# Turning the new states of a gated graph network by DMA instead of on TensorE

## What was changed

The transposes on TensorE and ScalarE's copies out of the banks are gone for the steps. The sync engine's queue issues four DMA transposes for each quarter, once both parts of its new state are in HT, straight into HN, and a semaphore for each quarter tells TensorE of them. Banks 6 and 7 no longer hold transposes, so the first halves of the next step's sums for them are run early: bank 6 ahead of the last `hg`, bank 7 behind it. The sums of the other banks follow in pieces, and those of 4 and 5 wait for the tanh that reads these banks.

```diff
--- before.py
+++ after.py
@@ -226,8 +226,8 @@
         rz_deg, h_deg = sem("rz_deg"), sem("h_deg")
         rz_mm, rz_act, st_r, rs_f, rs_hi, rs_lo, h_mm, h_act = (sem(n) for n in (
             "rz_mm", "rz_act", "st_r", "rs_f", "rs_hi", "rs_lo", "h_mm", "h_act"))
-        new_f, new_hi, new_lo, back_mm, back_cp = (sem(n) for n in (
-            "new_f", "new_hi", "new_lo", "back_mm", "back_cp"))
+        new_f, new_hi, new_lo = (sem(n) for n in ("new_f", "new_hi", "new_lo"))
+        back_in = [sem(f"back_in{c}") for c in range(NC)]
         o1_mm, o1_act, o1_hi, o1_lo, o2_mm, o2_x, o2_out, row_in, bo_hi, bo_lo = (sem(n) for n in (
             "o1_mm", "o1_act", "o1_hi", "o1_lo", "o2_mm", "o2_x", "o2_out", "row_in", "bo_hi", "bo_lo"))
 
@@ -322,6 +322,15 @@
             sp.dma_start(b_row[0:1, 0:D], w["l3_o2b"].rearrange("(a n) -> a n", a=1)).then_inc(row_in, 16)
             sp.wait_ge(x_out, 16)
             sp.dma_start(XF, x_dram.rearrange(rows, p=P)).then_inc(x_back, 16)
+            for step in range(STEPS - 1):
+                for c in range(NC):
+
+                    sp.wait_ge(new_hi, step * (K * NC) + K * (c + 1))
+                    sp.wait_ge(new_lo, step * (K * NC) + K * (c + 1))
+                    for s in range(2):
+                        for k in range(K):
+                            sp.dma_start_transpose(HN[:, 4 * c:4 * c + 4, s, k * P:(k + 1) * P],
+                                                   HT[:, s, k, c * CH:(c + 1) * CH]).then_inc(back_in[c], 16)
             out_v = out.rearrange(rows, p=P)
             for t in range(T // 2):
                 sp.wait_ge(o2_x, 2 * t + 2)
@@ -718,45 +727,25 @@
                                        start=False, stop=(k == K - 1 and a == 1))
                 return mm
 
+            def part(step, n, t0, t1):
+
+                for c in range(t0 // 4, t1 // 4):
+                    pe.wait_ge(back_in[c], step * (2 * K * 16))
+                    sum_part(AT, n, 4 * c, 4 * c + 4, q_mm[0])
+
             def step_sums(step):
-
-                def part(n, t0, t1):
-                    sum_part(AT, n, t0, t1, q_mm[0])
-
-
-                for n in range(3):
+                part(step, 7, 0, TH)
+                for n in range(4):
                     pe.wait_ge(rz_act, step * (4 * NC) - K * 2 + n + 1)
-                    pe.wait_ge(back_cp, step * (2 * NC) - 4)
-                    part(n, 0, T // 2)
-                back(step - 1, NC - 2)
-                pe.wait_ge(rz_act, step * (4 * NC))
-                part(3, 0, T // 2)
-                for n in range(4):
-                    pe.wait_ge(back_cp, step * (2 * NC) - 2)
-                    part(n, T // 2, T - 4)
-                back(step - 1, NC - 1)
-                for n in range(4):
-                    pe.wait_ge(back_cp, step * (2 * NC))
-                    part(n, T - 4, T)
-                for n in range(4, K * NC):
-                    part(n, 0, T)
-
-            def back(step, c):
-                for q in range(2):
-                    if c == 0:
-                        pe.wait_ge(q_lo[0], step * (K * NC) + 6 + q + 1)
-                    else:
-                        pe.wait_ge(back_cp, step * (2 * NC) + 2 * (c - 1) + q + 1)
-                    pe.wait_ge(new_hi, step * (K * NC) + K * (c + 1))
-                    pe.wait_ge(new_lo, step * (K * NC) + K * (c + 1))
-                    for i in range(2):
-                        t = 4 * c + 2 * q + i
-                        for s in range(2):
-                            for k in range(K):
-                                mm = t_.transpose(
-                                    PS16[6 + q][:, i * 2 * D + s * D + k * P:i * 2 * D + s * D + (k + 1) * P],
-                                    HT[:, s, k, t * P:(t + 1) * P], ident[:, :])
-                    mm.then_inc(back_mm, 1)
+                    part(step, n, 0, TH)
+                for t in (TH, T - 4):
+                    for n in range(4):
+                        part(step, n, t, t + 4)
+                for n in (4, 5):
+                    pe.wait_ge(h_act, step * (K * NC) - K + n - 4 + 1)
+                    part(step, n, 0, T)
+                for n in (6, 7):
+                    part(step, n, TH, T)
 
             def step_gates(step, last):
                 def rz(c):
@@ -786,12 +775,10 @@
                 hg(0)
                 rz(2)
                 hg(1)
-                if not last:
-                    back(step, 0)
                 rz(3)
                 hg(2)
                 if not last:
-                    back(step, 1)
+                    part(step + 1, 6, 0, TH)
                 hg(3)
 
             first_sums(AT, 3, q_mm[0])
@@ -1014,13 +1001,6 @@
                         a_.activation(HT[:, 0, k2, c * CH:(c + 1) * CH], HG[:, k2, :], ACT.Copy)\
                             .then_inc(new_hi, 1)
 
-                def back_out(c):
-                    for q in range(2):
-                        act.wait_ge(back_mm, step * (2 * NC) + 2 * c + q + 1)
-                        t = 4 * c + 2 * q
-                        a_.activation(HN[:, t:t + 2].rearrange("p t s d -> p (t s d)"), PS16[6 + q], ACT.Copy)\
-                            .then_inc(back_cp, 1)
-
                 gates(0)
                 rs_high(0)
                 gates(1)
@@ -1031,20 +1011,12 @@
                 rs_high(2)
                 tanh(1)
                 new_high(1)
-                if not last:
-                    back_out(0)
                 gates(3)
                 rs_high(3)
                 tanh(2)
                 new_high(2)
-                if not last:
-                    back_out(1)
                 tanh(3)
-                if not last:
-                    back_out(2)
                 new_high(3)
-                if not last:
-                    back_out(3)
 
             def sums_scalar(step):
                 for n in range(K * NC):
```

## What the kernel has to compute

```python
state = prop_state
for _ in range(5):
    s_in  = state @ in_W.T + in_b
    s_out = state @ out_W.T + out_b
    a_in, a_out = Af @ s_in, AfT @ s_out        # Af: 2048 x 2048, symmetric, 0 or 1
    a = concatenate([a_in, a_out, state])
    r = sigmoid(a @ r_W.T + r_b)
    z = sigmoid(a @ z_W.T + z_b)
    joined = concatenate([a_in, a_out, r * state])
    h_hat = tanh(joined @ h_W.T + h_b)
    state = (1.0 - z) * state + z * h_hat
out = tanh(state @ o1_W.T + o1_b) @ o2_W.T + o2_b
```

## Baseline

| what | value |
|---|---|
| median of 3 runs | 1154.4 us (1153.01 to 1156.4) |
| span of the profiled execution | 1154.0 us |
| TensorE matmul busy | 1066.6 us, 92% |
| VectorE busy | 662.2 us, 57% |
| ScalarE busy | 510.7 us, 44% |
| of the chain that ended last, on TensorE | 74% |

### Profiler output for the unedited kernel

How to read it: one execution, slowest core, us unless ns; L and a number is a source line. 1 busy time by engine, 2 the same in 40 slices (tenths; PEclk the granted TensorE clock), 3 DMA queues, 4 the chain that set the end, 5 groups by cost and what they waited for, 6 DMA issues and landing times.

```text
span 1154.0 us, 18329 instructions
## 1 busy us (share of the span) xinstructions
PE 1066.6 (92%) x7781; PEld 628.3 (54%) x7781; DVE 662.2 (57%) x1163; ACT 510.7 (44%) x688; POOL 57.9 (5%) x83
## 2 busy tenths in 40 slices
PE   3879988999699999889999999999999999999988
PEld 2429878898445954644444444444444444444435
DVE  5698999889840640681377117721584147612784
ACT  5459688989550450361234213521342124321433
POOL 4022110000000000530000000000000000000000
PEclk9999999999899999999999999999999999999999
DMA  8900010001210000021000000000000000000002
GB/s 149 151 13 38 39 38 38 38 39 57 55 38 1 29 5 1 1 97 50 1 1 1 1 1 1 1 1 1 1 1 1 1 1 1 1 1 1 1 0 73
DMA packets 19992, 27.85 MB, mean 24 GB/s; under 512 B 3012, under 2 KB 16840, under 8 KB 18888
## 3 DMA queue, kind: packets, MB, share of 16 engines
q1 hardware_dynamic: 16840, 22.50, 5.7%
q0 software_dynamic: 2304, 4.20, 3.7%
q10 hardware_dynamic: 768, 0.00, 0.0%
HBM read 35.01 MB, written 4.26 MB: 34 GB/s over the span
## 4 chain that ended last, share of the span: by engine, by line
PE 74%; DVE 10%; issue 3%; ACT 3%; DVEq 0%; ACTq 0%
PE ps L480 33%; PE ps L717 13%; PE ps L713 13%; PE ps L526 5%; PE ps L624 4%; DVE arena L1225 3%; PE ps L610 3%; DVE arena L1211 2%; DVE arena L1154 1%; ACT arena L1021 1%; PE ps L813 1%; PE ps L659 1%; PE ps L756 1%; PE ps L456 1%; DVE arena L1195 1%
## 5 line engine op out<-in xcount | busy, mean ns | idle before, releaser
L480 PE MATMUL ps<-arena 128*128 128x512 fp8e4 x1792 | 393.1, 380 | 11.2 <-ACT arena L1021 11.2
L480 PEld LDWEIGHTS ps<-arena 128*128 128x128 f16 x1792 | 173.9, 98 | 218.1 <-issue 8.0
L518 DVE SCALAR_TENSOR_TENSOR arena<-ps,arena 128x512 f16<-128x512 f32 x56 | 38.6, 691 | 260.3 <-ACT arena L512 257.8
L892 ACT ACTIVATE arena<-arena 128x2048 fp8e4<-128x2048 f32 x96 | 183.4, 1988 | 3.3 <-PE ps L624 3.3
L713 PE MATMUL ps<-arena 128*128 128x512 f16 x720 | 175.0, 379 | 0.0
L717 PE MATMUL ps<-arena 128*128 128x512 f16 x720 | 175.0, 379 | 0.0
L624 PE MATMUL ps<-arena 128*128 128x132 f16 x2048 | 131.2, 225 | 18.4 <-DVE arena L1154 11.6
L624 PEld LDWEIGHTS ps<-arena 128*128 128x128 fp8e4 x2048 | 123.5, 100 | 22.7 <-DVE arena L1225 8.9
L512 ACT ACTIVATE arena<-ps 128x512 f16<-128x512 f32 x56 | 33.4, 597 | 224.9 <-PE ps L480 224.8
L1392 DVE SCALAR_TENSOR_TENSOR ps<-degb,vcol,ps 128x512 f32<-128x512 f16 x120 | 88.6, 751 | 56.5 <-PE ps L717 56.5
L717 PEld LDWEIGHTS ps<-arena 128*128 128x128 f16 x720 | 70.5, 98 | 84.9
(11 more groups left out here) (139 smaller groups left out, 906.0 us busy)
## 6 DMA issues: line engine op xcount, KB each, us to landing
arena<-source_scores SPq DMA_DIRECT2D x8, 1024.0 KB, 4.5
arena<-in_adj_t POOLq DMA_DIRECT2D x16, 256.0 KB, 19.7
arena<-in_x SPq DMA_DIRECT2D x2, 1024.0 KB, 7.8
residual<-arena SPq DMA_DIRECT2D x1, 2048.0 KB, 7.5
arena<-residual SPq DMA_DIRECT2D x1, 2048.0 KB, 8.1
out<-arena SPq DMA_DIRECT2D x8, 256.0 KB, 2.1
arena<-in_l_r_t SPq DMA_DIRECT2D x3, 256.0 KB, 2.7
arena<-in_l_z_t SPq DMA_DIRECT2D x3, 256.0 KB, 3.4
```

What stands on the lines that cost most here:

```text
L480: mm = nc.tensor.matmul(PS[:, n, :], HN[:, t, s, k * P:(k + 1) * P], adj[:, t, c * CH:(c + 1) * CH], start=(t == 0 and s == 0), stop=(t == ...
L518: nc.vector.scalar_tensor_tensor(QT[:, 1, k, c * CH:(c + 1) * CH], PS[:, n, :], 1.0 / ST, QT[:, 0, k, c * CH:(c + 1) * CH], ALU.mult, ALU. ...
L892: a_.activation(MS[:, n % NM, :], SBC[h % 2], ACT.Relu, scale=BIG, bias=BIGS[:, h, t:t + 1], saturate=False).then_inc(y_act, 1)
```

## Measured

Change in run time: -2.4%.

The changed kernel takes 1127.34 us (median of 4 runs, 1125.25 to 1128.86) against 1155.4 us (1153.01 to 1156.74) for the kernel before: a ratio of 0.9758, 95% interval 0.9733 to 0.9783.

What follows compares the result with a forecast made beforehand. TensorE was taken to set the pace: 4.2 us of transposes and 2.8 us of waits make 7.0 us a step, 28 us over four steps. 1154.4 - 28 + 0 to 4 gives about 1128 us, range 1124 to 1185.

Steps and rivals of the forecast that it cites:

- TensorE bounds the steps: Over a whole step, 728 to 852 us, TensorE sets the pace and nothing waits on it for long.
- 4.2 us a step for the transposes: In TensorE's own order, the 64 transposes of a step go away, saving 4.2 us a step.
- 2.8 us a step of waits for ScalarE's copies: In TensorE's order, the two waits a step for ScalarE's copies of the transposed banks go away, saving 2.8 us.
- The DMA transposes land in time: 16 DMA transposes a step, 6 to 10 us a quarter; the second quarter has 9.3 us, the third some 19, fourth about 17.
- The allowed 0 to 1 us of wait a step: At the sums of bank 6, TensorE waits between nothing and 1 us a step for the second quarter's DMA transposes.
- The way to the other side, DMA transposes of 5 us each, one after another, and about 1210 us: Late quarters hold TensorE up 14 us net a step; chance of slower 0.28, none given for this way alone.
- The new order hides the last quarter's latency behind the sums of five banks: At the end of a step, first halves of five banks' sums cover the last quarter's latency; no separate size given.

## Looking back

### Why the prediction was right

The main cause of the measured outcome is that the 64 transposes of the new state in each step, and TensorE's waits for ScalarE's copies of them, left TensorE's program order, which is the path in these steps. A step of the last layer went from 124.11 to 117.42 us, 6.70 us less, four times: 26.8 of the 27.6 us by which the profiled spans differ.

The timeline of the kernel before has both parts of the 6.70 us, at the second quarter's transposes and at the fourth's:

```profile
743.04 1.06 PE L756 MATMUL ps<-ident,arena 128*128 128x128 f16 x16
...
743.93 1.46 PE L713 MATMUL ps<-arena 128*128 128x512 f16 x6
...
747.28 1.23 ACT L1014 ACTIVATE arena<-arena 128x512 f16<-128x512 f32 x2 [2.56 <-DVE arena L1426]
...
747.82 1.46 PE L717 MATMUL ps<-arena 128*128 128x512 f16 x6
...
748.42 1.92 ACT L1021 ACTIVATE arena<-ps 128x1024 f16<-128x1024 f16 x2
...
750.48 10.52 PE L480 MATMUL ps<-arena 128*128 128x512 fp8e4 x48 [1.21 <-ACT arena L1021]
...
772.09 1.06 PE L756 MATMUL ps<-ident,arena 128*128 128x128 f16 x16
772.74 1.94 ACT L1021 ACTIVATE arena<-ps 128x1024 f16<-128x1024 f16 x2 [8.28 <-PE ps L756]
...
774.73 1.47 PE L480 MATMUL ps<-arena 128*128 128x512 fp8e4 x6 [1.58 <-ACT arena L1021]
```

- **TensorE bounds the steps.** Right. After the change its instructions follow each other with no wait at all in the four steps. With 64 unread transposes a step put back on TensorE beside the DMA transposes, the kernel took 1141.54 us instead of 1127.34, and a step 120.99 us instead of 117.42.
- **4.2 us a step for the transposes.** The mechanism was right, the term somewhat too large: the 64 put back cost 3.57 us a step. The rows show it too. A group of 16 has a row of 1.06 us, but the matmul behind it starts 0.89 us after it (743.04 to 743.93), and four times that is 3.56 us.
- **2.8 us a step of waits for ScalarE's copies.** Right, somewhat too small: what the transposes leave of 6.70 us is 3.13 us. With DMA for only the second and the fourth quarter of each step, those that TensorE waited for, and half of the transposes still on TensorE, a step took 119.20 us. That is 117.42 plus 1.79 us for 32 transposes, with no wait left, so the whole 3.13 us belonged to these two quarters. The 2.8 us are idle time, counted from the end of the row before. Counted from where the next matmul would have started by the distances of the rows (1.30 us behind 747.82, 0.89 us behind 772.09), the waits are 750.48 - 749.12 and 774.73 - 772.98, together 3.1 us. Both terms thus erred by the same overlap of rows, in opposite directions, and their sum, 7.0 us, came out at 6.70.
- **The DMA transposes land in time.** Right, but on an estimate from plain transfers, since the kernel before had no DMA transpose. The prediction put one at 1.5 to 2.5 us and a quarter, four one after another, at 6 to 10 us. The queue issued one every 1.27 us, the last landed 2.5 us after its issue, and a quarter took 6.3 us: inside the range, put together otherwise. The allowed 0 to 1 us of wait a step was none. With every transpose issued twice the kernel took 1132.77 us, and TensorE waited 2.9 us over the four steps. In the changed kernel the second quarter, the tightest, has some 4.7 us to spare, more than the prediction reckoned. One reason is that the sums wait for each quarter separately and the first one's matmuls go ahead.
- **The way to the other side, DMA transposes of 5 us each, one after another, and about 1210 us.** It did not come: one is issued every 1.27 us. The stated range ended at 1185 us and did not hold this rival's own time.
- **The new order hides the last quarter's latency behind the sums of five banks.** This step was not needed. With the DMA transposes but the sums in their old order the kernel took 1126.68 us, a step 117.41 us, with no wait. Four banks' half sums and quarter sums are cover enough; the two freed banks added nothing that can be measured.

The two waits had different reasons. The fourth quarter's sums follow its transposes directly, so TensorE stood for the whole copy. The second quarter's transposes were over before 744.2, and 5.2 us of gates followed them. In ScalarE's program `new_high(2)`, which writes the high part of the third quarter's new state, stood ahead of the copies. ScalarE was idle for 2.56 us until it could start that at 747.28, so the copies began at 748.42 only. Copying first might have removed this wait without any DMA; no run tried it.

### What to carry to other kernels

Where one engine bounds the time, work that another unit can do is worth its full time on that engine, and also the waits that it brings: here the 64 transposes cost TensorE 3.57 us a step, and its waits for ScalarE's copies of them 3.13 us. The DMA transposes, 6.3 us for a quarter, cost nothing here because each quarter's new state was there longer than that before TensorE's first use of it. So compare the time from ready to wanted with the time of the whole chain of transfers, and not of one. The busy time of a short group and the idle time before an instruction both carry the overlap of rows; what either costs is read from start to start. Split a change into its parts before crediting all of them: the new use of two banks came with this one and gave nothing.

### What the runs showed of the hardware

DMA transposes within on-chip memory came off their queue one every 1.27 us, while the DMA engines were idle for much of the time. In the stretches of the changed kernel while a quarter is turned, and between (span, then busy us of each engine, TensorE's granted clock, mean busy share of the 16 DMA engines, GB/s):

```profile
719.00:726.90 7.90, 7.90 (x38) 3.59 (x37) 6.45 (x12) 2.60 (x4) 0.00 (x0) 1.00 0.00 0
726.90:734.00 7.10, 7.10 (x34) 3.23 (x33) 5.83 (x10) 3.76 (x6) 0.00 (x0) 1.00 0.36 74
734.00:742.40 8.40, 8.40 (x41) 3.82 (x39) 6.95 (x11) 2.61 (x4) 0.00 (x0) 1.00 0.00 0
```

The engines were busy 36% of the time at 74 GB/s in the stretch of four, which includes the time before the first and after the last packet. With every transpose issued twice, eight follow each other, and from 730 to 738 us of that run the engines were busy 49% of the time at 98 GB/s. The queue issued 128 KB every 1.27 us, 103 GB/s. The Trainium skill, "Advanced Engine Details and Errata", section "X-Bar Transpose (TRN2)", expects 350 to 400 GB/s of such transfers. No run here came near it, with one queue and transfers of 128 KB, and for such transfers the measured rate counts. That the issue is the limit is argued from the engines' idle share, a mean over the 16, and not shown; larger or fewer transfers were not tried.

The transfers are also finely cut: packets under 512 bytes went from 3012 to 37828 on the page, 34816 for 64 transposes, 544 each. TensorE's matmuls did not slow down beside them: the granted clock stayed at 1.00 in these stretches and the mean of a matmul of 512 columns in the step at 379 ns, as before.
